# First expert layer: VectorE's list factors and additions in four operations of 512 columns

### Which function is being tuned?

```python
scores = jax.nn.softmax(xt @ Wr, axis=-1)
G, idx = jax.lax.top_k(scores.T, k)
X_in = xt[idx]
h = jax.nn.gelu(jnp.einsum('ekd,edh->ekh', X_in, W1) + b1[:, None, :], approximate=False)
X_e = jnp.einsum('ekh,ehd->ekd', h, W2) + b2[:, None, :]
contrib = (G[..., None] * X_e).reshape(E * k, D)
out = jnp.zeros((N, D), dtype=x.dtype).at[idx.reshape(-1)].add(contrib)
```

### What does the change do?

`one_hot` and `add_fetched` each issue four operations on four tiles (512 columns) in place of one on sixteen tiles; the semaphore is raised once, by the last of the four. Waits and everything else are as before.

```diff
         def one_hot(e):
             after(dve, listd, e - 1)
-            nc.vector.tensor_tensor(hot_low[:, e % 2, :, :], lowf[:, :, DENSE + e].unsqueeze(2).broadcast_to([128, NT, 128]),
-                                    lanes.unsqueeze(1).broadcast_to([128, NT, 128]), ALU.is_equal).then_inc(hotd, 1)
+            for c in range(NCH):
+                ts = slice(4 * c, 4 * c + 4)
+                last = nc.vector.tensor_tensor(hot_low[:, e % 2, ts, :], lowf[:, ts, DENSE + e].unsqueeze(2).broadcast_to([128, 4, 128]),
+                                               lanes.unsqueeze(1).broadcast_to([128, 4, 128]), ALU.is_equal)
+            last.then_inc(hotd, 1)
...
         def add_fetched(e):
             dve.wait_ge(summed, e + 1)
             dve.wait_ge(back_loaded[e % 2], 16 * (e // 2 + 1))
-            nc.vector.tensor_tensor(acc[:, :, :], acc[:, :, :], fetched[:, e % 2, :, :], ALU.add).then_inc(summed, 1)
+            for c in range(NCH):
+                ts = slice(4 * c, 4 * c + 4)
+                last = nc.vector.tensor_tensor(acc[:, ts, :], acc[:, ts, :], fetched[:, e % 2, ts, :], ALU.add)
+            last.then_inc(summed, 1)
```

### What does the profiler show before the change?

One profiled execution on the slowest core, in us unless ns is written; L12 is line 12 of the kernel. 1 busy time (PEld: TensorE's weight loads), 2 busy tenths in 40 slices (PEclk: granted clock), 3 DMA queues, 4 the chain that ended last, 5 costly groups with the idle time before them and its releaser, 6 DMA issues.

```text
span 1095.9 us, 22430 instructions
## 1 busy us (share of the span) xinstructions
PE 862.3 (79%) x7624; PEld 628.1 (57%) x7624; DVE 754.6 (69%) x1779; ACT 615.4 (56%) x1143; POOL 431.0 (39%) x487
## 2 busy tenths in 40 slices
PE   4899999999999978879626137899553269999994
PEld 3677778877888866646415126233343247676763
DVE  5677777777777655747755975443558667888886
ACT  3556666656666545246332225888340447888885
POOL 3644455545445512287830410000340642444342
PEclk9899999999999997979856556899766659999998
DMA  5710000100000001013650000000000000100001
GB/s 191 270 58 21 1 19 0 34 0 0 0 0 0 1 1 41 9 41 84 195 143 1 0 0 1 2 2 2 1 0 1 1 20 11 29 20 25 23 10 39
DMA packets 37819, 35.55 MB, mean 32 GB/s; under 512 B 6568, under 2 KB 28544, under 8 KB 37760
## 3 DMA queue, kind: packets, MB, share of 16 engines
q1 hardware_dynamic: 35968, 31.00, 9.4%
q0 software_dynamic: 1792, 3.79, 1.3%
HBM read 23.43 MB, written 11.34 MB: 32 GB/s over the span
## 4 chain that ended last, share of the span: by engine, by line
PE 48%; DVE 21%; POOL 12%; ACT 8%; issue 7%; SPq 1%; DMA 1%; POOLq 0%; DVEq 0%; ACTq 0%
PE psum L470 9%; PE psum L442 5%; PE psum L1447 4%; PE psum L456 4%; PE psum L1459 4%; POOL m_w L1415 3%; POOL m_sums L931 3%; PE psum L1987 3%; ACT x L195 3%; PE psum L422 2%; ACT area L2102 2%; DVE a_nmax L625 2%; POOL area L670 2%; PE psum L417 2%; DVE area L617 2%
## 5 line engine op out<-in xcount | busy, mean ns | idle before, releaser
L554 ACT ACTIVATE area<-psum,a_nmax 128x128 f32<-128x128 f32 (+2 forms) x192 | 104.8, 581 | 110.9 <-DVE a_nmax L625 97.1
L470 PE MATMUL psum<-area 128*128 128x129 f32 x1152 | 157.4, 282 | 3.2 <-DVE acc L636 1.8
L670 POOL TENSOR_TENSOR area<-area 128x512 f32<-128x512 f32 x64 | 81.1, 1267 | 179.9 <-DVE area L618 179.9
L470 PEld LDWEIGHTS psum<-area 128*128 128x128 f32 x1152 | 138.6, 192 | 13.4 <-issue 4.0
L625 DVE TENSOR_REDUCE a_nmax<-psum 128x1 f32<-128x128 f32 (+7 forms) x128 | 97.0, 758 | 70.5 <-PE psum L445 68.6
L173 POOL TENSOR_TENSOR ln_rstd<-ln_var_eps,half_exponent 128x4 f32<-128x4 f32 x36 | 38.8, 1079 | 243.8 <-DVE ln_var_eps L163 243.2
L442 PE MATMUL psum<-area 128*128 128x512 f16 (+3 forms) x576 | 115.9, 329 | 4.7 <-ACT area L526 3.6
L1543 DVE TENSOR_TENSOR area<-area 128x512 f16<-128x512 f32 x128 | 88.4, 732 | 27.4 <-ACT area L1514 24.2
L1447 PE MATMUL psum<-area 128*128 128x512 f16 x384 | 96.9, 390 | 6.7 <-POOL area L1421 4.3
L564 ACT ACTIVATE area<-psum 128x128 f32<-128x128 f32 (+2 forms) x192 | 87.0, 488 | 25.9 <-PE psum L456 25.9
L1508 ACT ACTIVATE area<-psum,m_b1T 128x512 f32<-128x512 f32 x128 | 84.8, 687 | 29.3 <-DVE area L1543 19.1
(11 more groups left out here) (320 smaller groups left out, 1704.3 us busy)
## 6 DMA issues: line engine op xcount, KB each, us to landing
m_sums<-area SPq DMA_DIRECT2D x28, 256.0 KB, 3.7
m_w<-L_ffn_W_in SPq DMA_DIRECT2D x32, 128.0 KB, 2.2
area<-L_ffn_W_in SPq DMA_DIRECT2D x15, 256.0 KB, 3.3
x<-L_attn_x_in SPq DMA_DIRECT2D x4, 256.0 KB, 4.9
m_rows<-x SPq DMA_DIRECT2D x4, 256.0 KB, 2.4
area<-m_sums SPq DMA_DIRECT2D x4, 256.0 KB, 3.8
out<-x SPq DMA_DIRECT2D x4, 256.0 KB, 2.3
area<-L_attn_w_aq_in SPq DMA_DIRECT2D x1, 512.0 KB, 6.2
```

Of the source, the lines that this page charges most:

```text
L470: last = nc.tensor.matmul(o, PT[:, no % RING, j, :], vo[:, b, 4 * g + j, 0:129], start=(g == 0 and j == 0), stop=(4 * g + j == ORDER[p]))
L554: last = nc.scalar.activation(P[:, p % 2, 512 * hf:512 * hf + m], S[sl + hf][:, 0:m], ACT.Exp, bias=nmax[:, p % 2:p % 2 + 1])
L670: nc.gpsimd.tensor_tensor(qk32[:, r % 2, :], t1[:, (r + 1) % 2, :], t2[:, (r + 1) % 2, :], ALU.add).then_inc(qk_sum, 1)
```

### How long did it take before?

| | us |
|---|---|
| median of 3 runs (1096.86 to 1099.14) | 1098.78 |
| the profiled execution, its own time | 1097.75 |
| its span | 1095.9 |
| PE busy | 862.3 (79%) |
| DVE (VectorE) busy | 754.6 (69%) |
| ACT busy | 615.4 (56%) |
| POOL (GpSimd) busy | 431.0 (39%) |
| `one_hot`: 7 operations of 2048 columns, from 454.4 to 489.0 us | 2.28 each |
| `add_fetched`: 6 operations of 2048 columns, from 522.8 to 554.2 us | 2.29 each |

### What happened to the run time?

Change in run time: -0.34%.

The changed kernel takes 1095.55 us (median of 14 runs, 1091.82 to 1099.28), the kernel before 1098.97 us in the same number of runs (1096.13 to 1101.2). The ratio is 0.9966, 95% interval 0.9953 to 0.998: 3.4 us less. Single executions of either kernel lie up to 3.7 us from their median, so one execution alone says nothing on a difference of this size; what follows is read from the stretch in which the change acts.

A forecast was written before the change was run, and what follows sets the result against it. The chain was taken to run through TensorE and VectorE until about 502 us, then GpSimd; 2.0 us less there, plus 0.2 us for the last addition, gave 1.8 us off 1098.8: 1097.0 us, 8 in 10 between 1094.6 and 1099.6.

The forecast's parts named there:

- GpSimd waits for VectorE's current instruction: On GpSimd: descriptor writing gets in only between two VectorE instructions; eleven stretched issues, about 14 us, should keep a third.
- the way to slower that the prediction named: Each short VectorE operation stops GpSimd anew, no stall shrinks, the added 0.2 us each remain: about 1099.8 us; slower: 0.08.
- The cost on VectorE and TensorE: Four VectorE operations take some 2.5 us, not 2.28; paid twice before TensorE's list products, so weighing comes 0.4 us later.
- Most of the 10 us is lost to waiting for weighed rows: GpSimd's scatters can't run ahead of weighed rows, delivered every 6.8 us; last issue ends at 547.0 us, 2.0 us less.
- Plus 0.2 us for the last addition: Behind the last scatter, the sixth addition on VectorE, before the last join, takes 0.2 us more.

### Why the time lay in the predicted range, and which step was off

**Main cause.** The kernel got 3.4 us faster (1098.97 to 1095.55 us, ratio 0.9966, interval 0.9953 to 0.998) because GpSimd's scatter issues were no longer held up by VectorE's 2048-column additions, so that the last fetch left SyncE's queue 3.5 us earlier (99.0 us after the first list factor of `one_hot` before, 95.5 us after), and with it the 26 parameter loads of later layers that stand behind it in this queue and for which the next layer waits. Of the 3.5 us, 1.6 us are the earlier end of GpSimd's last issue and 1.9 us the earlier landing of the last scatter. Dividing the additions alone gave 1094.58 us against 1099.01 us, ratio 0.9964, interval 0.9947 to 0.9981: the whole gain.

**The numbers.** The prediction was 1097.0 us, 1.8 us less than before, with 8 chances in 10 for 1094.6 to 1099.6 us. The time measured, 1095.55 us, lies inside, but the gain of 3.4 us is nearly twice the one forecast. The outcome that the prediction held likeliest, within 0.2% of the kernel before (0.54), did not come; faster by over 0.2%, to which it gave 0.38, did.

**GpSimd waits for VectorE's current instruction: right for the long operations, and now narrower.** The prediction took it that descriptor writing gets in between two instructions, since a scatter begun inside a long addition ended 0.84 us after it. Divided, the scatters there take at most 1.5 us, where 2.0 to 2.5 us had been, and GpSimd's busy time fell from 431.0 to 420.7 us; 10 us had been forecast. So the way to slower that the prediction named, each short operation stopping GpSimd as long as before, did not come. What the prediction left out is the kind of instruction: with each addition replaced by a reduction that reads one tensor and lasts 2.29 us, a scatter in its middle took 0.97 us, while a gather beside a whole list factor, which reads two, took 2.80 us in the same run. The Trainium skill, page "SBUF — State Buffer", section "Who interferes with whom", says that a VectorE instruction with two inputs in SBUF contends with a GpSimd instruction that reads SBUF; the section "SBUF: two separate sides" adds that whoever starts first holds the shared pair for its whole instruction. The trace agrees with the first. With the second it agrees where VectorE starts first: the scatter issued inside the addition of 522.80 us ended only after it. The other order shows no hold-up here: an addition begun at 548.41 us, inside a scatter issued at 548.04 us, took 2.29 us like the others. The former section also infers that a `tensor_tensor` doesn't hold up descriptor generation; here the measurement decides, 2.53 us against 0.97 us for an indirect DMA.

**The cost on VectorE and TensorE: right.** Four operations were to cost 2.5 us instead of 2.28, and the weighed rows to come 0.4 us later. They take 2.49 us, and the rows of the sixth expert come 0.53 us later (82.12 instead of 81.59 us after the first list factor).

**Most of the 10 us is lost to waiting for weighed rows: right.** The prediction ended the last issue at 547.0 us; it ended at 546.95 us. So close a match owes something to luck, as everything in this execution was 0.46 us early; counted from the first list factor it ended 1.6 us earlier than before, where 2.0 us were forecast. POOL now idles for up to 1.8 us ahead of an expert's scatters until VectorE has weighed its rows.

**"Plus 0.2 us for the last addition": the step that failed.** It assumed that behind the last scatter everything is as before except that the last addition is 0.2 us longer, so that the kernel gains 1.8 us. Two things were wrong in it.

- The landing wasn't constant. Before, the last scatter was issued 0.1 us behind a fetch of 1 MB and landed 4.4 us after its issue ended; after the change it was issued 1.0 us ahead of that fetch and had landed at most 2.4 us after. This 1.9 us was not in the sum. It is no fixed part of the gain either: with the additions divided alone, the last scatter was issued 1.2 us behind the fetch and landed 4.4 us after its issue ended, as before; there GpSimd's last issue ended 2.1 us earlier than before and the stretch from the first list factor to the next layer's head mask product was 2.5 us shorter.
- The last addition isn't on the path. The chain goes from the last fetch's issue through 26 parameter loads in SyncE's queue, which all count up one semaphore, to the quantizing of a later layer's weights on VectorE, which waits for the full count. With those loads moved ahead of the first fetch and nothing else changed, the kernel before took 1096.03 us against 1100.49 us (ratio 0.9964, interval 0.9949 to 0.9979), though its last scatter issue ended no earlier. With the loads moved in both kernels, the change shortens the stretch to the head mask product by 0.57 us, where it was 3.0 us with the loads in their place (one execution of each).

The sum as the profile has it: 1.6 us from GpSimd's end, 1.9 us from the landing, less 0.5 us because behind the fetch's issue the way to that product got longer (23.28 us, it was 22.75 us; the fetch's own issues and the first load's take longer in SyncE's queue): 3.0 us.

**What stays open.** Dividing the list factors alone gave 1096.35 us against 1099.01 us (ratio 0.9977, interval 0.9962 to 0.9992), though in its profile, taken of its slowest execution, the stretch is no shorter than before and a fifth whole addition meets a scatter at 546.6 us. The two halves together gain no more than the additions alone. Whether the typical execution of that kernel misses this meeting was not measured.

Nor is it settled when GpSimd gets in between two instructions. The longest issue of all, the gather of 3.53 us at 496.16 us, stands beside short operations and is there after the change too (VectorE and GpSimd, after; L1216 are 16 additions of 128 columns, each with two inputs in SBUF):

```profile
493.45 4.28 DVE L1216 SCALAR_TENSOR_TENSOR acc<-area,m_gated,x 128x128 f32<-128x128 f32 x16
496.49 3.26 POOL L924 DMA_INDIRECT area<-m_rows,m_slots  x1 [0.30 <-issue]
497.65 1.29 DVE L1234 TENSOR_TENSOR area<-area 128x512 f16<-128x512 f32 x2
```

It ends 0.81 us after the second of the 512-column operations, the offset of the others, though six earlier instructions of VectorE had ended while it ran; two gathers issued before it beside the same 16 additions took 1.07 and 1.01 us. In the changed kernel with the loads moved this gather took 4.57 us. So dividing an operation is no sure way to let GpSimd in, and why it worked for the 512-column pieces and not here is open.

### What carries over to other kernels?

Where GpSimd issues indirect DMAs one behind another, look for those that are longer than the rest and compare their ends with VectorE's instructions: a constant offset behind a long operation on two SBUF tensors (0.81 to 0.85 us here) is a hold-up, and dividing that operation into pieces of 512 columns costs VectorE little (0.2 us in 2.3 here). Check in the profile that GpSimd does get in: beside pieces of 128 columns one gather still took 3.26 us. Then ask what the queue's end releases: what came earlier on GpSimd was worth 3.0 us and not 0.57 us because small loads of later layers stood behind the last fetch in a queue that issues in order, and everyone waited for the last of them; moving those loads gained as much by itself (ratio 0.9964). A transfer's landing time is not a constant of the kernel: whether the last scatter was issued ahead of or behind a large fetch made 1.9 us between the two profiled executions.

### What did the runs show of the hardware that was not expected?

The last scatter landed together with the large fetch (within 0.8 us) whenever it was issued after it, and early when it was issued ahead of it. A fetch's landing is read from the start of the addition that waits for it, a scatter's from the issue of the last fetch:

| kernel | 1 MB fetch issued, us | last scatter issued, us | scatter landed, us | fetch landed, us |
|---|---|---|---|---|
| before | 547.96 | 548.04 | 553.4 | 554.2 |
| additions divided alone | 544.47 | 545.69 | 551.0 | 550.9 |
| list factors divided alone | 546.96 | 550.05 | 553.3 | 552.9 |
| before, loads moved | 546.56 | 549.58 | 553.0 | 552.7 |
| changed | 547.01 | 545.98 | 549.4 or earlier | 553.1 |
| changed, loads moved | 546.77 | 545.80 | 549.2 or earlier | 553.4 |

The packets show the same. GpSimd's DMAs are the queue `software_dynamic`, SyncE's are `hardware_dynamic`, and a scatter has 32 packets. Packets, MB and share, before, from 549 to 551 us:

```profile
q1 hardware_dynamic: 187, 0.38, 73.9%
```

before, from 551 to 553 us:

```profile
q1 hardware_dynamic: 295, 0.60, 92.9%
q0 software_dynamic: 32, 0.07, 11.4%
```

and after, from 547 to 548 us:

```profile
q0 software_dynamic: 32, 0.07, 18.9%
```

Before, the last scatter's issue had ended at 549.01 us, but its packets started only at 551.85 us, near the end of the fetch's. After the change they started at 547.52 us, and the fetch's first at 548.46 us. Why the DMA engines served them in this order is not shown; no run moved the fetch alone.
